# Inverse decays of the projections moved from VectorE to GpSimd, with a regrouped output norm and paced TensorE fillers, in a gated delta attention and top-k feed-forward kernel

## The chip, the cores and the metric

The kernel runs on the 8 NeuronCores of one Trainium2 chip, one program for all. Each core computes 128 of the 1024 output tokens; nothing is exchanged between cores. The time is device microseconds (us) of the slowest core. The engines are PE (TensorE), DVE (VectorE), ACT (ScalarE), POOL (GpSimd) and SP (SyncE, which issues all DMAs). All arithmetic is fp32, and a program-level matmul shows as two MATMUL records in the trace.

## The reference, cut to what matters

```python
q, k, v = silu(dwconv_causal(x @ W.T, 4 taps))      # 16 heads of 128, for each of Wq, Wk, Wv
a = sigmoid(x @ Wa.T + ba)                          # decay per head and channel
beta = sigmoid(x @ Wb.T + bb)
def step(St, (kt, qt, vt, at, bt)):                 # one token, per head, St is 128x128
    err = St kt - vt
    Sn  = at * St - (bt * err) kt^T
    return Sn, Sn qt
o = (out - mean) * rsqrt(var + 1e-5) * ln_g + ln_b  # per head
x = layernorm(x + (o * sigmoid(x @ Wg.T)) @ Wo.T)
z = x @ ternary(W_syn).T + b_syn                    # 1024 wide
hidden = where(z >= (102nd largest z), relu(z), 0)
x = layernorm(layernorm(x + hidden @ ternary(W_out).T + b_out) * gamma + beta)
...
```

## The kernel before, in words

Three stages follow each other. `project` (to about 131 us) forms q, k, v and the decays for 512 tokens, `recur` (to about 614 us) runs the recurrence in 16 chunks of 32 tokens, 8 leaves of 4 tokens each, and `finish` does the head norm, the gate, the output projection and the feed-forward. Every engine has its own instruction list in written order; semaphores order the engines against each other (`wait_ge` blocks the engine's queue, `then_inc` counts). Nothing is scheduled at run time.

**Projection.** Heads go in 4 groups of 4. `ORDER` gives the order of the 16 units of a group on PE: K0 V0 Q0, K1 V1 Q1, then the four decay units A0 to A3, then K2 V2 Q2 and K3 V3 Q3 (numbers within a group). A unit is two matmuls (L218). After unit Q of head h, PE runs `key_products(h - 2)` (L198), which waits until POOL has written the pair product `pr` of that head (L405). Below, kp(h) and pair(h) are these two of head h = 0 to 15. For each head ACT applies the last tap of K and V of the next head (L248), then SiLU of K and V (L264), then Q; after the first head of a group it does the exponentials of the four decay units (L283). DVE does the other taps (L305). The inverse decay of a head is ia = min(ex + 1, 1e8), 128x512, read contiguously from `ex` and written with a stride of four elements (L331): on DVE, two in the head with hh = 1 and two in the head with hh = 2 (hh is the head's number in its group).

POOL's loop over heads (`gpsimd` of `project`) begins each head h with pair(h - 1), which waits for SiLU of K of head h - 1. At hh = 0 it then does `values` of the group before, at hh = 1 `chunk_decays` of the group before, and at hh = 3 `products` (L395, which need the four inverse decays) and `output_decays` (L427 to L429). `recur` begins when the last group's `values` are there.

**The last chunk and the head norm.** The norm over the 128 channels of a head works on the four output chunks 0 to 3 (`EARLY` is 3, so chunks 0 to 2 are the early ones). A matmul by `norm` centres a chunk (L1585), ACT squares it and scales it by ln_g (L1604, L1600), one-column matmuls add up the squares (`variances`, L1595), ACT takes the root (L1611 and L1702), DVE the reciprocal (L1616), DVE spreads it on diagonal blocks (`diagonal`, L1619), PE multiplies ones by these (`scales`, L1636), and DVE scales and gates (L1741, L1746). In the last chunk of `recur` the early chunks are centred at leaves 3 to 5 and squared at leaves 4 to 6. After the recurrence PE does the 12 column sums of the early chunks, then 4 fillers (L1642, `keep_busy`: matmuls whose result nobody reads), then it centres chunk 3, whose values DVE finishes at L1344.

**The search.** After the feed-forward's first matmul (L1678) DVE looks for the 102nd largest value in rounds of `max` (L1792) and `match_replace` (L1798), each counting the semaphore `found`. PE has 40 fillers in one piece before the transposes of `hid` (L1686) and the last matmuls (L1691).

Of the kernel before, what the change touches and what calls it, by code (L numbers as in the profile page):

```python
# [20 lines left out]
ALU = mybir.AluOpType  # L21
ACT = mybir.ActivationFunctionType

P = 128
# [38 lines left out]
def project(nc, ctx, sem, parts, ps, din, scratch, keep, hooks):  # L63
# [224 lines left out]
    def vector(dve):  # L288
# [29 lines left out]
        def inverse_decays(h):  # L318

            hg, j = divmod(h, HG)  # L320
            par = hg % 2
            dve.wait_ge(sig["a_exp"], h + 1)
            if j == 0:
                dve.wait_ge(sig["zeroed"], 4)
                if 48 * (hg // 2 - 1) + 48 > 0:
                    dve.wait_ge(sig["stored"][par], 48 * (hg // 2 - 1) + 48)
                if 3 * (hg - 2) + 3 > 0:
                    dve.wait_ge(sig["vr"], 3 * (hg - 2) + 3)
                if hg - 1 > 0:
                    dve.wait_ge(sig["cio"], hg - 1)  # L330
            nc.vector.tensor_scalar(ia[par][:, :, 0, :, j], ex[h % HG][:, :].rearrange("p (m t) -> p m t", t=LEAF),  # L331
                                         1.0, IA_MAX, ALU.add, ALU.min).then_inc(sig["ia"], 1)

# [4 lines left out]
        for h in range(H):  # L338
            hg, hh = divmod(h, HG)
            dve.wait_ge(sig["y"], 3 * h + 1)  # L340
            tap(K, h, 2)
            dve.wait_ge(sig["y"], 3 * h + 2)
            tap(V, h, 2)
            dve.wait_ge(sig["tap"], 6 * h + 1)
            tap(K, h, 1)
            dve.wait_ge(sig["tap"], 6 * h + 2)
            tap(V, h, 1)
            dve.wait_ge(sig["tap"], 6 * h + 3)
            tap(K, h, 0)
            dve.wait_ge(sig["tap"], 6 * h + 4)  # L350
            tap(V, h, 0)
            dve.wait_ge(sig["y"], 3 * h + 3)
            tap(Q, h, 2)
            if h >= 2:
                partner_keys(h - 2)
            dve.wait_ge(sig["tap"], 6 * h + 5)
            tap(Q, h, 1)
            if hh in (1, 2):
                inverse_decays(HG * hg + 2 * hh - 2)
            dve.wait_ge(sig["tap"], 6 * h + 6)  # L360
            tap(Q, h, 0)
            if hh in (1, 2):
                inverse_decays(HG * hg + 2 * hh - 1)
            if hh == 0 and hg > 0:
                leaf_decays(hg - 1)
            if h == 2:
                masked_strengths()
# [24 lines left out]
    def gpsimd(pool):  # L392
# [6 lines left out]
        def pair_products(h):  # L399
            hg, hh = divmod(h, HG)  # L400
            par = hg % 2
            pool.wait_ge(sig["silu"], 3 * h + 1)
            if h - 1 > 0:
                pool.wait_ge(sig["g_mm"], h - 1)
            nc.gpsimd.tensor_tensor(pr[h % 2][:, :].rearrange("p (m t) -> p m t", m=STEPS), ke[par][:, :, 0, 0:LEAF:PAIR, hh],  # L405
                                         ke[par][:, :, 0, 1:LEAF:PAIR, hh], ALU.mult).then_inc(sig["pr"], 1)

# [40 lines left out]
        for h in range(H):  # L448
# [7 lines left out]
            if hh == 1 and hg > 0:  # L456
                chunk_decays(pool, hg - 1)
            if hh == 3:
# [110 lines left out]
def recur(nc, ctx, sem, parts, ps, din, scratch, keep, norms, hooks, start, first_stored, store_rest, stored):  # L569
# [250 lines left out]
    def tensor(pe):  # L820
# [135 lines left out]
        def extras(c, l):  # L956
# [57 lines left out]
            if last and 3 <= l < 2 + OUT_CHUNKS:  # L1014
# [5 lines left out]
                norms["centre"](pe, l - 3)  # L1020
            if l == LEAVES - 1 and not last:
# [509 lines left out]
def finish(nc, ctx, sem, parts, ps, din, scratch, out, keep, norms, tiles_free, values_free, start):  # L1531
# [45 lines left out]
    CENTRED, SCALES, VAR = (7, 4, 5, 2), (0, 1, 3, 6), 7  # L1577
    SPARE = 4
    flat = lambda c: oa[:, c, :, :].rearrange("p h t -> p (h t)")
# [10 lines left out]
    def variances(pe, chunks):  # L1590

        for c in chunks:
            for b in range(BLOCKS):
                i = BLOCKS * c + b
                mm = nc.tensor.matmul(ps[:, VAR, i:i + 1], squares(c)[:, P * b:P * b + P], ones[:, 0:1], start=True, stop=True)  # L1595
        mm.then_inc(sig["var_mm"], 1)

# [9 lines left out]
    norms.update(centre=centre, read=centred_read, squares=squared)  # L1607

    def root_first(act):
        act.wait_ge(sig["var_mm"], 1)  # L1610
        nc.scalar.activation(rs[:, 0:EARLY * BLOCKS], ps[:, VAR, 0:EARLY * BLOCKS], ACT.Sqrt, scale=1.0 / P, bias=eps).then_inc(sig["sd"], 1)  # L1611

    def diagonal(dve, tile, n, cols):
# [4 lines left out]
        k = cols.stop - cols.start  # L1618
        nc.vector.tensor_tensor(tile.rearrange("p (b i) -> p b i", i=P), ident[:, :].unsqueeze(1).broadcast_to([P, k, P]),  # L1619
                                     rs[:, cols].unsqueeze(2).broadcast_to([P, k, P]), ALU.mult).then_inc(sig["diag"], 1)  # L1620
# [11 lines left out]
    def tensor(pe):  # L1632
# [12 lines left out]
        pe.wait_ge(sig["sq"], EARLY)  # L1645
        variances(pe, range(EARLY))
        keep_busy(4, SCALES[0])
# [3 lines left out]
        for c in range(EARLY - 1):  # L1651
            scales(c)

        pe.wait_ge(sig["sd"], 1)
        pe.wait_ge(sig["sq"], EARLY + 1)
        variances(pe, [EARLY])
        scales(EARLY - 1)
        pe.wait_ge(sig["diag"], 2)
        scales(EARLY)
# [20 lines left out]
        keep_busy(40, SCALES[0])  # L1680
# [13 lines left out]
    def scalar(act):  # L1694
# [5 lines left out]
        act.wait_ge(sig["var_mm"], 2)  # L1700
# [22 lines left out]
    def vector(dve):  # L1723
# [24 lines left out]
        diagonal(dve, sq[:, :, :].rearrange("p c x -> p (c x)"), 0, slice(0, EARLY * BLOCKS))  # L1748
        scaled(0)
        scaled(1)  # L1750
        gated(0)
        diagonal(dve, sq_last[:, :], 1, slice(EARLY * BLOCKS, OUT_CHUNKS * BLOCKS))
        steps = 2
        gated(1)
        scaled(2)
        scaled(3)
        gated(2)
        gated(3)
# [191 lines left out]
```

## Time and profile before

| | us |
|---|---|
| median of 3 runs | 691.81 (691.47 to 692.9) |
| the profiled execution, whole | 690.82 |
| its span, first to last instruction of the slowest core (core 2) | 688.8 |
| spans of the 8 cores | 682.7 to 688.8 |

| engine | busy us | share of the span |
|---|---|---|
| PE | 610.4 | 89% |
| DVE | 507.4 | 74% |
| POOL | 389.1 | 56% |
| ACT | 296.8 | 43% |

The shares are means over three stages of different limits. The profile's 40 slices show DVE at 9 tenths only in places in the projection (first 131 us) and in the search near the end, PE at 9 or 8 tenths nearly everywhere, and a granted TensorE clock at or near full except in two of the last four slices, where it is 8 and 6 tenths.

### The profile page before, as it was taken

The page shows a single profiled execution, that of the slowest core. Times are in us where ns is not written, and L with a number is a line of the kernel's source. Part 1 is how long each engine was busy: PE and PEld are TensorE (multiplying, and loading weights), DVE is VectorE, ACT ScalarE, POOL GpSimd, SP SyncE. Part 2 cuts the span into 40 slices and gives each one's busy share as a digit, 9 for nine tenths or more (in the row PEclk, how much of TensorE's full clock was granted, in tenths as well). Part 3 has the DMA queues.
Part 4 walks back from the last instruction along what each step waited for, and adds up shares of the span by engine and source line. Part 5 has one row for each costly group of instructions (what it writes and reads, how often), then busy time and mean ns, then how long its engine had stood idle before and what let it go on. Part 6 is the DMA issues. An engine that isn't in the chain of part 4 may idle for free.

```text
span 688.8 us, 16528 instructions; the slowest of 8 cores (682.7 to 688.8 us)
## 1 busy us (share of the span) xinstructions
PE 610.4 (89%) x5982; PEld 440.2 (64%) x5982; DVE 507.4 (74%) x1303; ACT 296.8 (43%) x906; POOL 389.1 (56%) x477
## 2 busy tenths in 40 slices
PE   5979898799989989999999898989998989999954
PEld 2444444567868667687786776757675757678643
DVE  3598999875757867768677787776869687743594
ACT  2886786755735344433434343333333324120101
POOL 8083946743737477685776866845574839440000
PEclk9999999989999999999999999999999999989986
DMA  8149787776175362463634523324040300450000
GB/s 254 44 112 316 206 278 236 202 220 216 37 205 145 124 215 85 147 166 109 217 109 124 177 70 123 115 71 169 2 169 2 143 33 13 140 199 1 0 0 9
DMA packets 50484, 89.64 MB, mean 130 GB/s; under 512 B 3922, under 2 KB 32083, under 8 KB 48100
## 3 DMA queue, kind: packets, MB, share of 16 engines
q1 hardware_dynamic: 50404, 88.58, 40.9%
q8 instruction: 49, 0.80, 0.5%
q14 instruction: 31, 0.25, 0.1%
HBM read 63.40 MB, written 24.84 MB: 128 GB/s over the span
## 4 chain that ended last, share of the span: by engine, by line
PE 48%; issue 17%; POOL 15%; DVE 13%; ACT 3%; DMA 2%; SPq 1%; POOLq 0%; DVEq 0%; ACTq 0%
PE ps L856 16%; DVE p_gp L1233 5%; PE ps L851 4%; PE ps L898 4%; PE ps L218 2%; PE ps L836 2%; POOL p_pr L405 2%; PE ps L862 2%; DVE p_top L1792 2%; DVE p_zw L1798 2%; PE ps L880 2%; PE ps L921 2%; POOL p_vr L395 2%; POOL p_wd L1408 2%; POOL p_pq L1408 2%
## 5 line engine op out<-in xcount | busy, mean ns | idle before, releaser
L1408 POOL TENSOR_TENSOR p_wd<-p_wd,p_rows 128x128 f32<-128x128 f32 (+2 forms) x95 | 107.5, 1132 | 85.1 <-DVE p_wd L1233 82.7
L856 PE MATMUL ps<-p_wd,p_gp 128*128 128x128 f32 x672 | 112.2, 288 | 0.0
L218 PE MATMUL ps<-p_xT,p_w 128*128 128x512 f32 (+1 forms) x256 | 96.4, 531 | 11.5 <-DMA p_w<-wpack 8.0
L1233 DVE TENSOR_TENSOR p_gp<-ps,keep_mn 128x256 f32<-128x256 f32 x224 | 101.7, 490 | 3.6 <-PE ps L851 3.6
L1096 ACT ACTIVATE p_rows<-ps 128x128 f32<-128x128 f32 (+1 forms) x128 | 39.5, 309 | 143.8 <-PE ps L836 143.1
L856 PEld LDWEIGHTS ps<-p_wd,p_gp 128*128 128x128 f32 x672 | 89.3, 192 | 14.7 <-issue 10.3
L305 DVE SCALAR_TENSOR_TENSOR p_y<-ps,p_cw,p_y 128x511 f32<-128x511 f32 (+2 forms) x144 | 79.4, 603 | 14.0 <-ACT p_y L248 13.7
L218 PEld LDWEIGHTS ps<-p_xT,p_w 128*128 128x128 f32 x256 | 46.7, 196 | 62.2 <-issue 54.3
L1237 DVE SCALAR_TENSOR_TENSOR p_u<-ps,keep_sc,p_ru 128x128 f32<-128x128 f32 x128 | 44.6, 349 | 42.8 <-PE ps L856 41.3
L1408 POOL TENSOR_TENSOR p_state<-p_state,p_decay 128x512 f32<-128x512 f32 x56 | 72.1, 1288 | 0.0
L1237 DVE SCALAR_TENSOR_TENSOR p_first<-ps,keep_sc,p_rows 128x128 f32<-128x128 f32 x128 | 45.5, 355 | 30.8 <-PE ps L856 24.0
L856 PE MATMUL ps<-p_first,p_gp 128*128 128x128 f32 x256 | 55.4, 298 | 11.3 <-DVE p_first L1237 9.6
L1408 POOL TENSOR_TENSOR p_ru<-p_rows 128x128 f32<-128x128 f32 x127 | 61.8, 490 | 0.9 <-ACT p_kt L1096 0.9
L1096 ACT ACTIVATE p_cols<-p_ke 128x128 f32<-128x128 f32 x128 | 55.8, 436 | 3.1 <-DMA p_vr<-scratch_vr 3.1
L836 PE MATMUL ps<-keep_ident,p_cols 128*128 128x128 f32 x280 | 53.8, 282 | 3.8 <-DMA p_vr<-scratch_vr 2.0
L856 PE MATMUL ps<-p_u,p_gp 128*128 128x128 f32 x224 | 50.4, 307 | 5.1 <-DVE p_u L1237 5.1
L856 PEld LDWEIGHTS ps<-p_first,p_gp 128*128 128x128 f32 x256 | 39.1, 193 | 21.3 <-issue 19.1
L1454 POOL TENSOR_TENSOR p_pd<-p_pd,p_vr 128x320 f32<-128x320 f32 x15 | 13.0, 865 | 69.0 <-DVE p_pd L1233 69.0
L851 PE MATMUL ps<-p_kk,p_ke 128*32 128x128 f32 (+7 forms) x1024 | 43.4, 241 | 9.1 <-DVE p_gq L1233 4.8
L856 PEld LDWEIGHTS ps<-p_u,p_gp 128*128 128x128 f32 x224 | 35.3, 195 | 18.5 <-DVE p_u L1237 9.8
L405 POOL TENSOR_TENSOR p_pr<-p_ke 128x256 f32<-128x256 f32 x15 | 17.7, 1181 | 50.1 <-ACT p_ke L264 50.1
L1233 DVE TENSOR_TENSOR p_wd<-p_u,p_rows 128x128 f32<-128x128 f32 x111 | 44.5, 401 | 0.0
(201 smaller groups left out, 1243.3 us busy)
## 6 DMA issues: line engine op xcount, KB each, us to landing
p_decay<-scratch_ac SPq DMA_DIRECT2D x14, 1024.0 KB, 5.4
p_w<-wpack SPq DMA_DIRECT2D x16, 512.0 KB, 11.2
p_ia<-scratch_ia SPq DMA_DIRECT2D x14, 512.0 KB, 4.1
p_ke<-scratch_ke SPq DMA_DIRECT2D x14, 512.0 KB, 4.9
p_rows<-scratch_al SPq DMA_DIRECT2D x104, 64.0 KB
scratch_ia<-p_ia SPq DMA_DIRECT2D x2, 2048.0 KB, 9.6
scratch_ke<-p_ke SPq DMA_DIRECT2D x2, 2048.0 KB, 12.0
scratch_ia<-p_ia SPq DMA_DIRECT2D x2, 1792.0 KB, 7.3
```

The costliest lines, as they stand in the source:

```text
L218: mm = nc.tensor.matmul(ps[:, BANK[u], 0:n], w[hg % 2][:, what, k, hh, :], xT[:, k, lo:S], start=(k == 0), stop=(k == KT - 1))
L305: ins = nc.vector.scalar_tensor_tensor(out=out, in0=old, scalar=cw[:, h, at + k:at + k + 1], in1=out, op0=ALU.mult, op1=ALU.add)
L395: mul = lambda o, a, b: nc.gpsimd.tensor_tensor(o, a, b, ALU.mult)
L405: nc.gpsimd.tensor_tensor(pr[h % 2][:, :].rearrange("p (m t) -> p m t", m=STEPS), ke[par][:, :, 0, 0:LEAF:PAIR, hh], ke[par][:, :, 0, 1:LE ...
L836: mm = nc.tensor.transpose(ps[:, CT, i * P:(i + 1) * P], cols[:, m % 2, i, :], ident[:, :])
L851: mm = nc.tensor.matmul(ps[32 * q:32 * q + 32, GB, P * i:P * i + HG * width[s]], leaf_rows(ke[par], q, s), side(q), start=True, stop=True)
L856: return nc.tensor.matmul(out, lhsT, rhs, start=False, stop=True, skip_group_check=True)
L898: mm = nc.tensor.matmul(ps[:, DP[j], P * i:P * i + P], kt[c % 2][rws, HG * half + i, :], ur[rws, HG * half + i, :], start=True, stop=True)
L1096: copy = lambda o, i: nc.scalar.activation(o, i, ACT.Copy)
L1233: mul = lambda o, a, b: nc.vector.tensor_tensor(o, a, b, ALU.mult)
L1237: scaled = lambda o, a, m, b: nc.vector.scalar_tensor_tensor(out=o, in0=a, scalar=sc[:, m:m + 1], in1=b, op0=ALU.mult, op1=ALU.mult)
L1408: mul = lambda o, a, b: nc.gpsimd.tensor_tensor(o, a, b, ALU.mult)
```

## The change

Inverse decays: the function moves from DVE's list to POOL's, as a GpSimd `tensor_scalar` with the same operands; the first head of a group is done at hh = 1 after `chunk_decays`, the other three at hh = 2, after pair(h - 1) and ahead of the next head's pair. Head norm: the column sums of chunks 0 and 1 move into leaves 6 and 7 of the last chunk and write PSUM bank 4, those of chunk 2 stay right after the recurrence, the 4 fillers ahead of the last centring go, the diagonals are made and waited for chunk by chunk, and DVE's order of scaling and gating changes. Search: the 40 fillers become 3 and then 2 behind every second count of `found` (19 times), and 2 behind the last.

```diff
@@ project: vector
-        def inverse_decays(h):          # the same body stands in gpsimd below
-            ...
-            nc.vector.tensor_scalar(ia[par][:, :, 0, :, j], ex[h % HG][:, :].rearrange("p (m t) -> p m t", t=LEAF),
-                                         1.0, IA_MAX, ALU.add, ALU.min).then_inc(sig["ia"], 1)
...
-            if hh in (1, 2):
-                inverse_decays(HG * hg + 2 * hh - 2)
...
-            if hh in (1, 2):
-                inverse_decays(HG * hg + 2 * hh - 1)
@@ project: gpsimd
+        def inverse_decays(h):
+            hg, j = divmod(h, HG)
+            par = hg % 2
+            pool.wait_ge(sig["a_exp"], h + 1)
+            if j == 0:
+                ...
+            nc.gpsimd.tensor_scalar(ia[par][:, :, 0, :, j], ex[h % HG][:, :].rearrange("p (m t) -> p m t", t=LEAF),
+                                         1.0, IA_MAX, ALU.add, ALU.min).then_inc(sig["ia"], 1)
...
             if hh == 1 and hg > 0:
                 chunk_decays(pool, hg - 1)
+            if hh == 1:
+                inverse_decays(HG * hg)
+            if hh == 2:
+                for n in range(HG * hg + 1, HG * hg + HG):
+                    inverse_decays(n)
             if hh == 3:
                 products(hg)
@@ recur: tensor, extras(c, l)
                 norms["centre"](pe, l - 3)
+            if last and l >= 6:
+                if l == 6:
+                    pe.wait_ge(sig["pb_ev"], OUT_CHUNKS - 1)
+                norms["variances"](pe, l - 6)
@@ finish
+    CENTRED, SCALES, VAR, EARLY_VAR = (7, 4, 5, 2), (0, 1, 3, 6), 7, 4
+    FOUND = 2 * (ROUNDS_HI + ROUNDS_LO) - 2
...
+    def early_variances(pe, c):
+        pe.wait_ge(sig["sq"], max(c + 1, 2))
+        pe.wait_ge(sig["gained"], max(c + 1, 2))
+        variances(pe, [c])
...
-        pe.wait_ge(sig["sq"], EARLY)
-        variances(pe, range(EARLY))
-        keep_busy(4, SCALES[0])
+        early_variances(pe, EARLY - 1)
         start(pe)
         centre(pe, EARLY)
         pe.wait_ge(sig["diag"], 1)
-        for c in range(EARLY - 1):
-            scales(c)
-        pe.wait_ge(sig["sd"], 1)
+        scales(0)
         pe.wait_ge(sig["sq"], EARLY + 1)
         variances(pe, [EARLY])
-        scales(EARLY - 1)
-        pe.wait_ge(sig["diag"], 2)
-        scales(EARLY)
+        for c in range(1, EARLY + 1):
+            pe.wait_ge(sig["diag"], c + 1)
+            scales(c)
...
-        keep_busy(40, SCALES[0])
+        keep_busy(3, SCALES[0])
+        for n in range(1, FOUND, 2):
+            pe.wait_ge(sig["found"], n)
+            keep_busy(2, SCALES[0])
+        pe.wait_ge(sig["found"], FOUND)
+        keep_busy(2, SCALES[0])
@@ finish: vector
-        diagonal(dve, sq[:, :, :].rearrange("p c x -> p (c x)"), 0, slice(0, EARLY * BLOCKS))
+        inverted(dve, 0, slice(0, EARLY * BLOCKS))
+        for c in range(EARLY):
+            diagonal(dve, c)
         scaled(0)
+        gated(0)
         scaled(1)
-        gated(0)
-        diagonal(dve, sq_last[:, :], 1, slice(EARLY * BLOCKS, OUT_CHUNKS * BLOCKS))
+        inverted(dve, 1, slice(EARLY * BLOCKS, OUT_CHUNKS * BLOCKS))
         steps = 2
+        diagonal(dve, EARLY)
         gated(1)
         scaled(2)
-        scaled(3)
         gated(2)
-        gated(3)
+        scaled(EARLY)
+        gated(EARLY)
```

## Rows read from the trace of the kernel before

**Rows 1.** Windows, 93 to 120 us: PE, PEld, DVE, ACT, POOL busy, clock, DMA

```profile
93.00:120.00 27.00, 24.64 (x73) 12.40 (x72) 26.11 (x46) 20.93 (x31) 17.56 (x25) 1.00 0.74 236
```

**Rows 2.** Timeline of PE: start, duration, operation, count [idle before, releaser]

```profile
49.29 0.86 PE L198 MATMUL ps<-p_pr,p_nones 128*128 128x256 f32 x2 [2.38 <-POOL p_pr L405]
49.94 12.49 PE L218 MATMUL ps<-p_xT,p_w 128*128 128x512 f32 x28
...
78.06 0.70 PE L198 MATMUL ps<-p_pr,p_nones 128*128 128x256 f32 x2 [1.80 <-DVE p_y L305]
78.59 10.91 PE L218 MATMUL ps<-p_xT,p_w 128*128 128x512 f32 x28
...
105.18 0.70 PE L198 MATMUL ps<-p_pr,p_nones 128*128 128x256 f32 x2 [1.84 <-DVE p_y L305]
```

**Rows 3.** Timeline of ACT, projection

```profile
89.10 0.78 ACT L248 ACTIVATE p_y<-ps,p_cw 128x512 f32<-128x512 f32 x1 [0.94 <-PE ps L218]
...
94.93 1.22 ACT L264 ACTIVATE p_ke<-p_y 128x512 f32<-128x512 f32 x1
```

**Rows 4.** Timeline of POOL, projection

```profile
38.90 1.51 POOL L405 TENSOR_TENSOR p_pr<-p_ke 128x256 f32<-128x256 f32 x1 [2.61 <-ACT p_ke L264]
...
96.22 1.17 POOL L405 TENSOR_TENSOR p_pr<-p_ke 128x256 f32<-128x256 f32 x1 [2.62 <-ACT p_ke L264]
...
103.98 1.14 POOL L405 TENSOR_TENSOR p_pr<-p_ke 128x256 f32<-128x256 f32 x1
...
123.34 1.17 POOL L405 TENSOR_TENSOR p_pr<-p_ke 128x256 f32<-128x256 f32 x1 [2.63 <-ACT p_ke L264]
```

**Rows 5.** POOL's groups by form: count, busy us, mean ns

```profile
L405 POOL TENSOR_TENSOR p_pr<-p_ke 128x256 f32<-128x256 f32 x15 | 17.7, 1181 | 50.1 <-ACT p_ke L264 50.1
L394 POOL MEMSET p_ia<- 128x4096 f32 x2 | 7.0, 3512 | 0.3 <-POOLq L1941 0.3
L428 POOL TENSOR_SCALAR keep_cio<-p_ia 128x128 f32<-128x128 f32 x4 | 2.1, 536 | 0.0
L385 POOL TENSOR_SCALAR keep_dd<-keep_al 128x64 f32<-128x64 f32 x4 | 1.5, 377 | 0.1
L1408 POOL TENSOR_TENSOR p_pq<-p_pq,keep_al 128x256 f32<-128x256 f32 x4 | 2.7, 668 | 3.5 <-DVE p_pq L1234 3.5
```

**Rows 6.** Windows of PE alone: stretch, us, busy (instructions), granted clock, DMA share, GB/s

```profile
50.00:53.00 3.00, 3.00 (x5) 0.50 1.08 253
...
103.00:107.00 4.00, 2.16 (x8) 1.00 1.04 345
...
675.00:681.00 6.00, 5.79 (x17) 0.50 0.02 3
```

**Rows 7.** Timeline of PE and DVE, end of the recurrence and norm

```profile
618.08 3.76 PE L1642 MATMUL ps<-p_norm,keep_ident 128*128 128x256 f32 x8
621.63 1.78 PE L1585 MATMUL ps<-keep_oa,p_norm 128*128 128x512 f32 x2
625.03 0.95 PE L1595 MATMUL ps<-p_norm,p_sq_last 128*128 128x1 f32 x8
...
617.48 1.05 DVE L1344 SCALAR_TENSOR_TENSOR keep_oa<-p_pq,keep_cio 128x128 f32<-128x128 f32 x4
```

**Rows 8.** Chain of waits, last 60 us: start, us, what ended last

```profile
613.79 0.95 PE ps L904 x6
...
630.77 7.12 PE ps L1665 x32
...
666.91 0.70 DVE p_top L1792
...
667.64 0.76 DVE p_zw L1798 x2
...
674.40 0.76 DVE p_hid L1810
...
677.17 5.61 PE ps L1691 x16
```

More of the change, by code:

```diff
@@ L316, in partner_keys @@
                                          ps[:, KB[h % 2], 0:S // 2].rearrange("p (m t) -> p m t", m=STEPS), ALU.mult).then_inc(sig["ke"], 1)
-        def inverse_decays(h):
[L320 to L330, printed above, removed]
-            nc.vector.tensor_scalar(ia[par][:, :, 0, :, j], ex[h % HG][:, :].rearrange("p (m t) -> p m t", t=LEAF),
-                                         1.0, IA_MAX, ALU.add, ALU.min).then_inc(sig["ia"], 1)
         def leaf_decays(hg, part=slice(0, STEPS)):
@@ L406, in pair_products @@
                                          ke[par][:, :, 0, 1:LEAF:PAIR, hh], ALU.mult).then_inc(sig["pr"], 1)
+        def inverse_decays(h):
[3 more added lines that the diff above has]
+            if j == 0:
+                pool.wait_ge(sig["zeroed"], 4)
+                if 48 * (hg // 2 - 1) + 48 > 0:
+                    pool.wait_ge(sig["stored"][par], 48 * (hg // 2 - 1) + 48)
+                if 3 * (hg - 2) + 3 > 0:
+                    pool.wait_ge(sig["vr"], 3 * (hg - 2) + 3)
+                if hg - 1 > 0:
+                    pool.wait_ge(sig["cio"], hg - 1)
+            nc.gpsimd.tensor_scalar(ia[par][:, :, 0, :, j], ex[h % HG][:, :].rearrange("p (m t) -> p m t", t=LEAF),
+                                         1.0, IA_MAX, ALU.add, ALU.min).then_inc(sig["ia"], 1)
         def products(hg):
@@ L1574, in finish @@
     sig = signals(sem, "p3_", "norm_in loaded cent_mm sq gained var_mm sd diag rs_mm scaled gated attn x1 xt_mm xt_ev z_mm zp z_ev zr_ev xb found y1 hid ht_mm ht_ev out_mm var root step res out")
-    CENTRED, SCALES, VAR = (7, 4, 5, 2), (0, 1, 3, 6), 7
+    CENTRED, SCALES, VAR, EARLY_VAR = (7, 4, 5, 2), (0, 1, 3, 6), 7, 4
     SPARE = 4
+    FOUND = 2 * (ROUNDS_HI + ROUNDS_LO) - 2
     flat = lambda c: oa[:, c, :, :].rearrange("p h t -> p (h t)")
@@ L1594, in variances @@
                 i = BLOCKS * c + b
-                mm = nc.tensor.matmul(ps[:, VAR, i:i + 1], squares(c)[:, P * b:P * b + P], ones[:, 0:1], start=True, stop=True)
+                mm = nc.tensor.matmul(ps[:, VAR if c == EARLY else EARLY_VAR, i:i + 1], squares(c)[:, P * b:P * b + P], ones[:, 0:1], start=True, stop=True)
         mm.then_inc(sig["var_mm"], 1)
+    def early_variances(pe, c):
+        pe.wait_ge(sig["sq"], max(c + 1, 2))
+        pe.wait_ge(sig["gained"], max(c + 1, 2))
+        variances(pe, [c])
     def gained(c):
@@ L1605, in squared, with inverted @@
         gained(c)
-    norms.update(centre=centre, read=centred_read, squares=squared)
+    norms.update(variances=early_variances, centre=centre, read=centred_read, squares=squared)
     def root_first(act):
-        act.wait_ge(sig["var_mm"], 1)
-        nc.scalar.activation(rs[:, 0:EARLY * BLOCKS], ps[:, VAR, 0:EARLY * BLOCKS], ACT.Sqrt, scale=1.0 / P, bias=eps).then_inc(sig["sd"], 1)
-    def diagonal(dve, tile, n, cols):
+        act.wait_ge(sig["var_mm"], EARLY)
+        nc.scalar.activation(rs[:, 0:EARLY * BLOCKS], ps[:, EARLY_VAR, 0:EARLY * BLOCKS], ACT.Sqrt, scale=1.0 / P, bias=eps).then_inc(sig["sd"], 1)
+    def inverted(dve, n, cols):
         dve.wait_ge(sig["sd"], n + 1)
@@ L1617, in diagonal @@
         dve.wait_ge(sig["step"], n + 1)
-        k = cols.stop - cols.start
-        nc.vector.tensor_tensor(tile.rearrange("p (b i) -> p b i", i=P), ident[:, :].unsqueeze(1).broadcast_to([P, k, P]),
-                                     rs[:, cols].unsqueeze(2).broadcast_to([P, k, P]), ALU.mult).then_inc(sig["diag"], 1)
+    def diagonal(dve, c):
+        nc.vector.tensor_tensor(squares(c).rearrange("p (b i) -> p b i", i=P), ident[:, :].unsqueeze(1).broadcast_to([P, BLOCKS, P]),
+                                     rs[:, BLOCKS * c:BLOCKS * c + BLOCKS].unsqueeze(2).broadcast_to([P, BLOCKS, P]), ALU.mult).then_inc(sig["diag"], 1)
     def sync(sp):
@@ L1699, in scalar @@
         squared(act, EARLY)
-        act.wait_ge(sig["var_mm"], 2)
+        act.wait_ge(sig["var_mm"], EARLY + 1)
         cols = slice(EARLY * BLOCKS, OUT_CHUNKS * BLOCKS)
```

## The prediction

> **What bounds the kernel now.** I read the windows by engine first, then the timelines of PE, ACT and POOL through the projection, then the chain of waits at the end. In a middle group of the projection DVE is busy 26.11 of 27.00 us and POOL only 17.56 [rows 1], so a reader would take DVE for the bound and POOL for the engine with room. The timelines say something else. PE's kp(11) begins at 105.18, 0.06 us after POOL's pair(11) ends (103.98 + 1.14 = 105.12) [rows 2, 4]; the releaser printed there, DVE, is misleading, while at 49.29 the same wait is put down to POOL [rows 2]. From there the work goes round in a loop that DVE is not in:
>
> - PE, kp(7) at 78.06 and then the four A units, K10 and V10, until ACT can take V10 at 89.10 [rows 2, 3]: 11.04 us;
> - ACT without a stop from 89.10 to the end of SiLU of K10, 94.93 + 1.22 = 96.15 [rows 3]: 7.05 us;
> - POOL, pair(10) at 96.22, `products`, `output_decays`, pair(11) to 105.12 [rows 4]: 8.97 us with the hand-over.
>
> Together 27.06 us, which is the group's whole period (78.06 to 105.18 is 27.12 [rows 2]). DVE runs beside it, nearly full. POOL's room lies in one place of the loop: it sits idle for 2.61 to 2.63 us between pair(4g + 1) and pair(4g + 2), in each of the four groups g = 0 to 3 [rows 4], where the first, the third and the last of the four stand, because ACT is not there yet. The other long idle time of POOL, 6 to 8 us, lies ahead of pair(4g + 1).
>
> **The change part by part.**
>
> *Inverse decays.* DVE loses 16 instructions, and I price that gain at nothing: DVE is in none of the three terms, so what it saves turns into idle time. POOL gains 16. The first of each group goes behind `chunk_decays` into the long idle time and is free. The other three go exactly into the 2.62 us gap; queued behind them on POOL are pair(4g + 2), `products`, `output_decays` and pair(4g + 3), for which PE's kp(4g + 3) and with it the loop waits.
>
> How long is one? The trace has no 128x512 TENSOR_SCALAR on POOL. It has 128x64 at 377 ns and 128x128 at 536 ns [rows 5]: 2.48 ns per element, so 0.536 + 384 x 0.00248 = 1.49 us, less some 0.04 by which neighbours overlap: 1.45 us. From below: a memset of 4096 elements takes 3512 ns [rows 5], 0.86 ns per element, so 0.44 plus a fixed part of 0.2 (377 ns less 64 x 2.48) makes 0.64 us. From above: the result is written with a stride; pair products, whose two inputs are strided, take 1181 ns for 256 elements where plain ones take 668 [rows 5], 1.0 ns per element and strided stream, so 1.45 + 0.51 = 1.96 us. I take 1.45, as it is the same operation at two sizes.
>
> Three of them are 4.35 us and lengthen the loop by d = 4.35 - 2.62 = 1.73 us, once in each of four groups, the last time ahead of the `products` on which the recurrence's start hangs: **+6.9 us**. The DMAs that hang on `products` (store of ia, the load of the weights two groups on) shift with it.
>
> The Trainium skill says otherwise of the price: "GPSIMD Engine Reference", section 4.1 (Engine selection), calls one-input work on GpSimd roughly line-rate and only two-input work about twice as slow. The two TENSOR_SCALAR sizes in this trace do not agree (2.48 ns per element); by that rule one instruction would be near the lower bound, and it is the first rival below.
>
> *The clock behind a longer wait.* At 49.29 PE had been idle for 2.38 us, the clock was then at half (1.2 of 2.4 GHz) in the stretch from 50 to 53 us [rows 6], and the block of 28 records took 12.49 us. Where the wait was 1.80 us the same block took 10.91 [rows 2], and around the wait of 1.84 the clock stayed at full [rows 6]. With d the waits ahead of kp(7) and kp(11) become some 3.5 us, longer than the one that cost 1.58. The block is in the loop, so twice 1.58: **+3.2 us**. Bounds: 0 (the clock holds) and, if the first wait also gets a second slow stretch, some 1 us more.
>
> *Column sums and last centring.* Before, after the last recurrence matmuls end at 614.74 [rows 8], PE does 24 records of sums to 618.1, then 8 filler records at half clock (0.44 each) until 621.63 and only then centres chunk 3 [rows 7], though its values were ready at 617.48 + 1.05 = 618.53. Now two thirds of the sums move into leaves 6 and 7. Eight of them take 0.81 us (625.03 to the next operation at 625.84); at leaf 6 they stand ahead of the product that leaf 7 waits for, so +0.8; at leaf 7 they run in PE's wait, of which 0.2 is not covered. The values of chunk 3 are then ready at about 619.5, and centring starts there instead of at 621.63: 2.1 us earlier. What is late next is the chain behind it, in which DVE now makes three diagonals, scales and gates in turn, and PE has been idle or in one-column work for some 5 us, so the clock is at half, as it was behind the sums before. Working it down: centring (1.6 at half clock) to 621.2, `scales(0)` (8 records, 1.7 at half clock) to 622.9, sums of chunk 3 to 624.0, then the root, `scales(1)` to 624.9, and on DVE scaled(1), the reciprocal, diagonal 3, gated(1), scaled(2), gated(2), scaled(3), gated(3), seven steps of 0.6 to 0.7 us and one short one: about 629.8 against 630.77 for the output projection's start [rows 8]. **-0.9 us**; -2 if the clock rises 2 us sooner, +0.5 if the 10 filler records that follow `scales(3)` run at half clock.
>
> *Paced fillers.* Before, the 40 fillers end well before the search does, and the transposes and last matmuls run at half clock [rows 6]; the 16 records of the last product take 5.61 us [rows 8], 0.35 each, where the 32 of the output projection take 0.2225 each at full clock (7.12 / 32). Now PE gets 4 records, 0.89 us, in each single round of 1.52 us (666.91 to the end of the replace plus hand-over [rows 8]) and more in the double rounds. Around 105 us PE paused for a like part of the time, busy 2.16 of 4.00 us, and the clock stayed at full [rows 6]; I expect the same here. Then the last product takes 3.56 us (-2.05), and transposes and copies ahead of it begin it some 0.75 sooner: **-2.8 us**. Bounds: -0.7 if the clock falls in the pause ahead of the transposes, -2.9. The last two fillers end at about 674.6, ahead of `hid` at 674.40 + 0.76, so they hold up nothing.
>
> **Sum.** +6.9 + 3.2 - 0.9 - 2.8 = +6.4 us. On the profiled execution, 690.8 (span 688.8 and 2.0 around it), that is 697.2; the median of the runs shown, 691.8, is 1.0 above it. Forecast: **698.2 us**.
>
> **The rivals.**
>
> 1. *POOL is faster than its two rows say, and the gap hides the moved work (other side).* At the lower bound, 3 x 0.64 = 1.9 us fit into 2.62; the loop is unchanged, and only the two edits at the end count: 691.8 - 3.7 = 688.1. The point from which it decides: at 0.87 us per instruction d begins; at 1.18 d alone (12 x 1.18 - 10.5) eats the 3.7. For it: the read is contiguous, and POOL's memset is this fast. Against it: TENSOR_SCALAR grows by 2.48 ns per element.
> 2. *The gap nearly covers it.* At 1.1 us, d is 0.7: +2.7, one slow block +1.6, less 3.7: 692.4. For it: the rows of 4 elements in L385 and L428 may be dear in themselves.
> 3. *The strided write costs as much as a strided read.* At 1.96 us d is 3.3: +13.0 + 3.2 - 3.7 = +12.5, so 704.3. For it: pair products.
> 4. *The clock holds in the longer waits.* +6.9 - 3.7: 695.0. For it: the PE wait is broken in two, as kp(4g + 2) gets late too.
>
> **How the numbers follow.** Forecast 0.36, rivals 0.21, 0.16, 0.12, 0.15. A measurement of this kernel tells 0.2% (1.4 us) from no change. Faster: rival 1 and a fifth of rival 2, 0.24. Same: half of rival 2, 0.08. Slower: the rest, 0.68. The range from 687.0 to 703.5 takes in the lower bound of the POOL price with a full gain at the end, and leaves out rival 3 for the most part; the forecast's own range, slower alone, is 694 to 703.5.
>
> **What would show it.** The L331 operation on POOL: its mean, against 1.45 us. POOL's idle time ahead of pair(4g + 2): gone, and the pairs at hh = 2 behind the third inverse decay without a pause. kp(3), kp(7), kp(11): later by 1.7, 3.5 and 6.8 us; the block behind kp(7) at 12.5 instead of 10.9, with the clock at half. The recurrence's start 10 us later, DVE in the projection with more idle time than before. At the end: centring of chunk 3 about 2 us closer to the last recurrence matmul, the output projection about 1 us; a full clock through the search, and a last product of 3.6 us. The prediction is wrong if POOL's instruction is under 1 us, or if PE turns out not to wait for pair(4g + 3).

## The result

The changed kernel takes 710.96 us (median of 4 runs, 710.63 to 716.09) against 692.36 for the kernel before beside it: ratio 1.0255, 95% interval 1.02 to 1.031, slower. I had forecast 698.2 with a range from 687.0 to 703.5: the side was right, the size was not. Ratios leave out slow executions, in which cores of one die ran longer at a lower granted clock.

Where the time went is read by cutting every core's span at marks in the timelines: DVE's first 128x128 operation of the recurrence (its start; `p_z`, L1297 before), the start of the last six recurrence matmuls (L904 before), the first record of the output projection, the first `hid` operation, and the end of DVE's last operation (the end). Medians over the 8 cores, in us:

| | before | after | difference | forecast |
|---|---|---|---|---|
| recurrence starts | 130.65 | 149.07 | +18.4 | +10.1 |
| column sums inside the last two leaves | 0 | 0.93 | +0.9 | +1.0 |
| last recurrence matmuls to output projection | 16.93 | 15.62 | -1.3 here, +0.4 over all runs (below) | -1.9 |
| `hid` to the end | 12.29 | 10.12 | -2.2 | -2.8 |

The column sums and the line below them stand in the forecast with -0.9 together. Of the remaining 2.8 us of the 18.6, 1.7 are chunk 2 of the recurrence (30.9 against 29.2 at the median), whose length scatters from core to core and run to run, as will be seen; the rest has no one stage, as medians by stage do not add up to the time of the slowest core. So the loss is made before the recurrence starts. The windows of one group there [rows 1] show no engine full, in 32 us instead of 27 (columns as in rows 1: PE, PEld, DVE, ACT, POOL busy, clock, DMA):

```profile
98.00:130.00 32.00, 26.33 (x73) 13.43 (x72) 24.65 (x42) 20.80 (x31) 27.37 (x28) 0.95 0.69 224
```

The moved instruction in POOL's groups by form (busy us, mean ns; the idle time before it), where [rows 5] had none of that shape:

```profile
L401 POOL TENSOR_SCALAR p_ia<-p_ex 128x512 f32<-128x512 f32 x16 | 39.4, 2462 | 3.4 <-ACT p_ex L283 2.1
```

It takes 2.46 us; I had taken 1.45 and set 1.96 as the upper bound. POOL's timeline of core 1, the slowest, shows what that does in the place of the 2.62 us gap [rows 4]:

```profile
93.79 2.48 POOL L401 TENSOR_SCALAR p_ia<-p_ex 128x512 f32<-128x512 f32 x1
99.95 1.15 POOL L385 TENSOR_TENSOR p_pr<-p_ke 128x256 f32<-128x256 f32 x1 [3.68 <-ACT p_ke L264]
101.18 7.55 POOL L401 TENSOR_SCALAR p_ia<-p_ex 128x512 f32<-128x512 f32 x3
108.82 1.14 POOL L385 TENSOR_TENSOR p_pr<-p_ke 128x256 f32<-128x256 f32 x1
```

The first inverse decay is free (POOL idles 3.68 us behind it), the other three run from 101.18 until pair(10) at 108.82. They fill the gap and overrun it by 7.55 - 2.62 = 4.93 us, and the group grows from 27.06 to some 32.1 us. PE's timeline on the same core is the answer to [rows 2]:

```profile
110.01 1.22 PE L198 MATMUL ps<-p_pr,p_nones 128*128 128x256 f32 x2 [4.27 <-POOL p_pr L385]
111.02 5.26 PE L218 MATMUL ps<-p_xT,p_w 128*128 128x512 f32 x12
117.68 0.70 PE L198 MATMUL ps<-p_pr,p_nones 128*128 128x256 f32 x2 [1.40 <-POOL p_pr L385]
118.21 10.91 PE L218 MATMUL ps<-p_xT,p_w 128*128 128x512 f32 x28
```

The long wait now stands ahead of kp(10), not kp(11), and the block that pays with half clock is the 12 records behind it (5.26 instead of 4.04 to 4.15, at a granted clock of 0.51 from 110 to 113 us), while the A block that is in the loop (the four A units and K, V and Q of the head behind them, 28 records) runs at 10.91. The chain of waits (start, us, what ended last) puts the three inverse decays of each group on the path; the first is listed too, but with 3.65 us behind it in which POOL does nothing. Those of one group:

```profile
93.79 2.48 POOL p_ia L401
96.27 3.65 issue
...
101.18 2.49 POOL p_ia L401
103.75 2.46 POOL p_ia L401
106.29 2.45 POOL p_ia L401
...
125.89 2.47 POOL p_ia L401
```

From 93.79 to 125.89, one inverse decay to the same one a group later, is 32.1 us.

At the end, PE and DVE on core 1, for [rows 8]:

```profile
695.55 1.99 PE L1655 MATMUL ps<-p_norm,keep_ident 128*128 128x256 f32 x8 [0.39 <-DVE p_zw L1814]
697.48 0.69 PE L1694 MATMUL ps<-p_bout,p_norm 1*128 1x256 f32 x2
698.10 1.09 PE L1699 MATMUL ps<-keep_ident,p_hid 128*128 128x128 f32 x8
699.45 3.72 PE L1704 MATMUL ps<-p_wout,p_ht 128*128 128x256 f32 x16 [0.25 <-ACT p_ht L1732]
...
696.95 1.41 DVE L1826 SCALAR_TENSOR_TENSOR p_hid<-p_z,p_least,p_zr 128x512 f32<-128x512 f32 x2
```

Windows of PE alone over the search, core 1 (columns as in rows 6):

```profile
664.00:698.00 34.00, 29.07 (x99) 1.00 0.00 0
```

The clock holds (1.00, where it had been 0.50 behind the search [rows 6]): the last product takes 3.72 instead of 5.61 us. But the first half of `hid` is there at 696.95 + 0.71 = 697.66, and the transposes begin at 698.10: the four fillers behind the last two counts run from 695.55 without a pause and hold them up by 0.4 us.

### The profile page after: what moved, and what is told of

The parts are those of the page before. It is cut to its first block, busy times and chain, and to the rows that moved or that the text cites. A ratio compares the mean times of both kernels' runs of the same rounds, so it can differ in the third digit from the quotient of the medians.

```text
span 709.3 us, 16527 instructions; the slowest of 8 cores (702.3 to 709.3 us)
## 1 busy us (share of the span) xinstructions
PE 620.4 (87%) x5980; PEld 443.0 (62%) x5980; DVE 503.1 (71%) x1289; ACT 297.6 (42%) x906; POOL 427.1 (60%) x493
## 4 chain that ended last, share of the span: by engine, by line
PE 47%; POOL 18%; issue 15%; DVE 14%; ACT 2%; DMA 2%; SPq 1%; POOLq 0%; DVEq 0%; ACTq 0%
PE ps L857 17%; POOL p_ia L401 6%; DVE p_gp L1238 5%; PE ps L852 5%; PE ps L899 4%; POOL p_pr L385 2%; PE ps L863 2%; PE ps L837 2%; PE ps L881 2%; DVE p_zw L1814 2%; DVE p_top L1808 2%; PE ps L922 2%; POOL p_vr L375 2%; PE ps L868 2%; PE ps L218 1%
## 5 line engine op out<-in xcount | busy, mean ns | idle before, releaser
L218 PE MATMUL ps<-p_xT,p_w 128*128 128x512 f32 (+1 forms) x256 | 98.7, 540 | 9.2 <-DMA p_w<-wpack 8.1
L218 PEld LDWEIGHTS ps<-p_xT,p_w 128*128 128x128 f32 x256 | 48.3, 201 | 60.7 <-issue 54.6
L857 PEld LDWEIGHTS ps<-p_u,p_gp 128*128 128x128 f32 x224 | 35.5, 196 | 18.6 <-DVE p_u L1242 9.8
L248 ACT ACTIVATE p_y<-ps,p_cw 128x512 f32<-128x512 f32 (+1 forms) x48 | 30.8, 663 | 28.8 <-PE ps L218 28.8
```

The source lines that it names most:

```text
L218: mm = nc.tensor.matmul(ps[:, BANK[u], 0:n], w[hg % 2][:, what, k, hh, :], xT[:, k, lo:S], start=(k == 0), stop=(k == KT - 1))
L248: nc.scalar.activation(y[n % 6][:, 0:m], ps[:, bank(what, h), lo:lo + m], ACT.Identity, bias=cw[:, h, at + 4:at + 5], scale=cw[:, h, at + ...
L857: return nc.tensor.matmul(out, lhsT, rhs, start=False, stop=True, skip_group_check=True)
```

## The experiments

The theory to test (the gap theory): what lies in POOL's 2.62 us gap beyond 2.62 us lengthens each group by that much; VectorE's saved time is worth nothing; the price of 2.46 us is made of parts that I had not counted. Rivals: the edits at the end carry a part of the loss, or an instruction on GpSimd costs its time wherever it stands. The runs stood on several chips, which differed, some by more than the effects sought, so I read mostly the marks of the table above, which each run gives for eight cores.

**The two halves alone.** First the edits at the end, with the inverse decays given back to VectorE (the second line beside it is the same for 2 * hh - 1):

```diff
-            if hh == 1:
-                inverse_decays(HG * hg)              # gpsimd, and the three at hh == 2
...
+            if hh in (1, 2):
+                inverse_decays(HG * hg + 2 * hh - 2)  # vector, as in the kernel before
```

> The changed kernel with its inverse decays given back to VectorE, so the edits at the end stand alone. Gap theory (all of the 18.3 us by which the recurrence starts later comes from three GpSimd instructions in a 2.6 us gap): DVE's first z-operation back at 130.7 us; at the end the 2.2 us of the last product and 1.3 to 1.7 us of the tail remain won, 1.0 us of sums in leaves 6 and 7 lost: 689 to 690.5 us against 692.4, ratio 0.996 to 0.998. Rival (the edits at the end carry the 2.7 us by which chunk 2 of the recurrence was longer): 692 us or more, with chunk 2 still longer than before on most cores.

Measured: start 130.29 (median of cores), `hid` to the end 10.12, ratio 0.9986 (0.9932 to 1.004). The late start has gone with the inverse decays. But the gain at the end was smaller than I expected: last matmuls to output projection is 16.99 at the median (15.27 to 17.76), no better than before, and the ratio does not tell this kernel from the one before.

Then the kernel before with only the inverse decays moved:

> The kernel before with only the inverse decays moved to GpSimd. Gap theory: recurrence starts at 149.0 us (+18.3), everything behind it as before, so 710.5 to 711 us, ratio 1.026. If chunk 2 is longer because of the late projection, 713 us, ratio 1.03. Rival (the edits at the end share in the loss): 706 us or less.

Measured: start 149.18, as in the full change, ratio 1.0343 (1.0284 to 1.0402). On this chip cores 2 and 3 had a lower granted clock (0.937 and 0.930; 0.958 to 0.968 on the others) and started 5 us later still (154.6 and 153.7), which makes the total; the other six have spans of 703.2 to 707.8 us. The moved inverse decays carry the whole of the late start. Chunk 2 of the recurrence was not longer: its length scatters from 26.4 to 33.3 us over cores, with means of 29.42 us over the 24 core records with three inverse decays in the gap (the change, this run and the run with one operation below) and 29.25 over the 88 others; split by the norm, 29.36 over the 40 records with the changed one and 29.25 over the 72 with the norm as before. That rival fell: the longer chunk of the first comparison is scatter.

**What the instruction's price is made of.** GpSimd instructions on zeros, added in its first two idle stretches of the kernel before:

```diff
+                ts(k1[:, S:2 * S], src, 0.0, IA_MAX, ALU.add, ALU.min)            # L455: two operations, plain
...
+            ts(ia[1][:, :, 0, :, 0], rows, 0.0, IA_MAX, ALU.add, ALU.min)         # L458: two, strided result
...
+            ts(ia[1][:, :, 0, :, 2], rows, 0.0, None, ALU.add)                    # L460: one, strided result
...
+            ts(k1[:, 3 * S:4 * S], src, 0.0, None, ALU.add)                       # L462: one, plain
...
+            nc.gpsimd.tensor_tensor(k1[:, 6 * S:7 * S], src, src, ALU.mult)       # L465
```

> The kernel before with GpSimd instructions added in its first two idle stretches, on zeros, to price one 128x512 tensor_scalar in its parts: two operations or one, result strided or contiguous. If the second ALU operation doubles the price: two operations contiguous 2.4 to 2.5 us, one operation strided or contiguous 1.25 to 1.5 us, 256 elements with two operations 1.25 us. If the strided write is what is dear: two operations contiguous 1.45 us, one operation strided 2.4 us, one contiguous 1.25 to 1.5. The total may be up to 3 us longer, since some of the added work can reach past the idle stretch.

Measured, POOL's groups by form on core 0:

```profile
L459 POOL TENSOR_SCALAR p_ia<-p_ke 128x512 f32<-128x512 f32 x1 | 2.6, 2616 | 0.1
L458 POOL TENSOR_SCALAR p_ia<-p_ke 128x512 f32<-128x512 f32 x1 | 2.4, 2443 | 0.1
L460 POOL TENSOR_SCALAR p_ia<-p_ke 128x512 f32<-128x512 f32 x1 | 2.0, 2021 | 0.1
L455 POOL TENSOR_SCALAR p_ke<-p_ke 128x512 f32<-128x512 f32 x1 | 1.9, 1932 | 0.1
L462 POOL TENSOR_SCALAR p_ke<-p_ke 128x512 f32<-128x512 f32 x1 | 1.5, 1480 | 0.0
L465 POOL TENSOR_TENSOR p_ke<-p_ke 128x512 f32<-128x512 f32 x1 | 1.0, 1040 | 0.1
```

L459 is a second instance of L458. Neither of my two explanations was the whole: both parts count, and they add up. One operation with a plain result is 1.48 us, the second operation adds 0.45 (1.93), the strided result 0.54 (2.02), both together 0.96 (2.44; 1.14 in the second instance, and 0.98 by the mean of the 16 in the changed kernel).

**Fewer in the gap.** Three of a group's four ahead of pair(4g+1), where POOL has 6.2 us, and one in the gap:

```diff
             if hh == 1:
-                inverse_decays(HG * hg)
+                for n in range(HG * hg, HG * hg + 3):
+                    inverse_decays(n)
             if hh == 2:
-                for n in range(HG * hg + 1, HG * hg + HG):
-                    inverse_decays(n)
+                inverse_decays(HG * hg + 3)
```

> The changed kernel with three of a group's four GpSimd inverse decays ahead of pair(4g+1), where GpSimd idled 6.2 us, and one in the 2.6 us gap ahead of pair(4g+2). Gap theory: three take 7.5 us, so pair(4g+1) comes 1.3 us late, the fourth fits the gap but for that: the group lengthens by 0.5 to 1.3 us (GpSimd would be busy 17.56 + 4 x 2.46 = 27.4 of a 27.06 us period), the recurrence starts at 133 to 136 us, total 692 to 696 us. Rival (an instruction on GpSimd costs its time wherever it stands, as it would if VectorE and GpSimd slowed one another): start still near 149 us, total near 711 us.

Measured: start 133.80, ratio 1.0025 (0.998 to 1.0069). The same 16 instructions cost 3 us instead of 18, so an instruction costs by its place. POOL's timeline, core 4, and the windows of a group there:

```profile
86.36 7.54 POOL L401 TENSOR_SCALAR p_ia<-p_ex 128x512 f32<-128x512 f32 x3
93.98 1.14 POOL L385 TENSOR_TENSOR p_pr<-p_ke 128x256 f32<-128x256 f32 x1
95.20 2.46 POOL L401 TENSOR_SCALAR p_ia<-p_ex 128x512 f32<-128x512 f32 x1
97.75 1.16 POOL L385 TENSOR_TENSOR p_pr<-p_ke 128x256 f32<-128x256 f32 x1
```

```profile
85.00:113.00 28.00, 24.10 (x72) 12.38 (x71) 25.57 (x44) 20.68 (x30) 27.00 (x27) 1.00 0.77 242
```

Both gaps are full, the group is 28.55 us (pair(9) at 93.98 to pair(13) at 122.53), and POOL, busy 27.00 of 28.00 us, is now the bound: four instructions of 2.46 us don't fit beside its 17.56 us [rows 1] in 27.06, wherever they stand.

**Shorter in the gap.** The upper limit is left out, so the instruction has one operation:

```diff
-                                         1.0, IA_MAX, ALU.add, ALU.min).then_inc(sig["ia"], 1)
+                                         1.0, None, ALU.add).then_inc(sig["ia"], 1)
```

> The changed kernel without the upper limit of the inverse decays (the min is left out), so GpSimd's instruction has one operation and a strided result: 2.02 us by the priced forms, three take 6.1 us and overrun the 2.62 us gap by 3.5. Gap theory: start at 130.4 + 18.6 x 3.5 / 4.93 = 143.6 us. Rival (the start is set by the changed order on GpSimd, or by the moved semaphores, and not by the length of the three): start still at 149 us.

Measured: 2.06 us per instruction, three take 5.82, the overrun is 3.2, and the start comes at 142.57; by the rule of the expectation with the measured overrun, 130.4 + 18.6 x 3.2 / 4.93 = 142.5. The start follows the length of the three. They stand in the gap of the third group, POOL, core 0, as

```profile
99.28 5.82 POOL L401 TENSOR_SCALAR p_ia<-p_ex 128x512 f32<-128x512 f32 x3
```

**Next to nothing in the gap, VectorE relieved.**

```diff
-            nc.gpsimd.tensor_scalar(ia[par][:, :, 0, :, j], ex[h % HG][:, :].rearrange("p (m t) -> p m t", t=LEAF),
+            nc.gpsimd.tensor_scalar(ia[par][:, 0:1, 0, :, j], ex[h % HG][:, 0:LEAF].rearrange("p (m t) -> p m t", t=LEAF),
```

> The changed kernel with each inverse decay on GpSimd cut to 4 of its 512 columns (the rest of the inverse decays is left at 1, so the state is not the reference's), so VectorE is relieved and GpSimd carries next to nothing. Gap theory, in which VectorE is in no term of the projection's loop: the recurrence starts as before, 130 to 131 us. Rival (the projection waits for VectorE, 26.1 of 27.0 us busy per group, and its 16 instructions of 0.65 us were worth moving): start up to 10 us earlier, 120 to 125 us.

Measured: start 130.66, as before; the three slivers take 0.86 us of the gap. The windows of core 0, same stretch as [rows 1]:

```profile
93.00:120.00 27.00, 24.37 (x73) 12.46 (x72) 24.60 (x42) 20.77 (x31) 18.55 (x28) 1.00 0.65 208
```

VectorE is relieved (24.60 us; 26.11 in [rows 1], 26.25 on core 0 before) and nothing comes of it. With VectorE's time free of charge the move would still have won nothing at this place.

**The fillers alone, without the late two.** The kernel before with the paced fillers, less those behind the last count (the diff is against the fillers of the change):

```diff
         for n in range(1, FOUND, 2):
             pe.wait_ge(sig["found"], n)
             keep_busy(2, SCALES[0])
-        pe.wait_ge(sig["found"], FOUND)
-        keep_busy(2, SCALES[0])
```

> The kernel before with the paced fillers alone, and without the two behind the last count, which ended 0.4 to 0.5 us after hid was ready. If only those fillers delay the transposes: stretch from hid to the end 9.6 to 9.8 us against 10.12 with them and 12.2 before, start and recurrence as before, total 2.4 us below before. If TensorE's clock falls in the pause that they leave: last product back at 5.6 us, stretch 11 to 12 us.

Measured: `hid` to the end 9.78 us on all cores, against 10.12 in the change and 12.29 before; ratio 0.9955 (0.9899 to 1.0011), medians 691.3 against 693.8. PE on core 1:

```profile
677.47 0.69 PE L1685 MATMUL ps<-p_bout,p_norm 1*128 1x256 f32 x2
678.61 1.32 PE L1690 MATMUL ps<-keep_ident,p_hid 128*128 128x128 f32 x8 [0.45 <-DVE p_hid L1814]
679.95 3.72 PE L1695 MATMUL ps<-p_wout,p_ht 128*128 128x256 f32 x16
```

PE waits 0.45 us for `hid` and the clock holds over that pause (granted 1.00 from 676.5 to 684 us). The stage is worth 2.5 us; the interval of the totals still takes in no change.

**Taking work out of the loop.** If the loop is PE 11.04, ACT 7.05 and POOL 8.97, it must shorten when something leaves POOL's part. The trimmed fillers, and `output_decays` behind pair(4g+3):

```diff
             if hh == 0 and hg > 0:
+                output_decays(hg - 1)
                 values(hg - 1)
...
             if hh == 3:
                 products(hg)
-                if hg + 1 < GROUPS:
-                    output_decays(hg)
```

> The kernel before with the trimmed fillers, and on GpSimd the four small output_decays instructions (1.7 us a group) moved behind pair(4g+3), out of the loop. Loop theory (11.04 on PE, 7.05 on ACT, 8.97 on GpSimd): the loop shortens by up to 1.7 us until VectorE (26.1 us busy of 27.06) binds, so 0.9 us a group; recurrence starts at 127 to 128 us instead of 130.4, total 5 to 6 us below before. Rival (the loop is not what sets the period; VectorE does): start at 130 us, total as with the fillers alone.

Measured: start 125.85 at the median (124.7 to 126.5 on six cores; 136.0 and 135.2 on cores 6 and 7, with a granted clock of 0.95), 5 us earlier rather than the 3 that I expected; total ratio 0.9839 (0.9768 to 0.991). Repeated on another chip:

> The kernel e9 (trimmed fillers, late output decays) beside e12, so that both are compared on one chip: start near 125.4 us and 6 to 8 us below the kernel before, if what the first run of it showed is the kernel's and not that chip's.

Measured: start 125.75, ratio 0.9897 (0.9822 to 0.9973). Windows and PE there, core 0:

```profile
92.00:118.00 26.00, 23.79 (x78) 12.30 (x77) 25.93 (x46) 20.82 (x31) 17.53 (x25) 1.00 0.77 239
```

```profile
47.59 10.97 PE L218 MATMUL ps<-p_xT,p_w 128*128 128x512 f32 x28
...
98.75 0.70 PE L198 MATMUL ps<-p_pr,p_nones 128*128 128x256 f32 x2 [0.26 <-POOL p_pr L405]
99.79 10.98 PE L218 MATMUL ps<-p_xT,p_w 128*128 128x512 f32 x28 [0.34 <-DVE p_y L305]
```

The wait for pair(11) [rows 2: 1.84 us] is down to 0.26, the group is 26.1 us (kp(7) at 72.67 to kp(11) at 98.75), and now VectorE, busy 25.93 of 26.00, looks like the bound: it has no pause in this group. Some 1.5 of the 5 us are not the loop but the clock: the first A block, 12.4 to 12.6 us on every core before (12.49 in [rows 2]), takes 10.94 to 10.98 here. The remaining 3.4 us are what I expected (2.4 to 3.4). That VectorE has no pause is where the idea of the change could pay, so two more runs moved two inverse decays of each group to POOL, ahead of pair(4g+1), and one of them moved pair(4g+3) as well. In these and the last run both engines count the inverse decays, so ACT's exponentials wait for all four of the group before:

```diff
             if hh == 1:                               # gpsimd
+                inverse_decays(HG * hg)
+                inverse_decays(HG * hg + 1)
...
+            if hg + 1 < GROUPS:                       # in products, second run only
+                pair_products(HG * hg + 3)
```

> The kernel with trimmed fillers and late output decays, and now the first two inverse decays of each group on GpSimd ahead of pair(4g+1), where it idles 5.2 us; the other two stay on VectorE. Two take 4.9 us and fit. If VectorE (25.93 us busy of a 26.0 us group there) is now what binds, it falls to 24.6 and the loop (27.06 - 1.7 = 25.4 us) binds next: start 0.6 us a group earlier, 123 to 124 us instead of 125.4, total 2 us less. Rival (VectorE still binds nothing): start unchanged at 125.4.

> As the one before, and pair(4g+3) on GpSimd also ahead of the j4 and j3 products (2.5 us), so that TensorE's wait for it comes 2 us sooner. If GpSimd's part of the loop is what binds there, the group falls from 25.4 to VectorE's 24.6 us: start 120 to 122 us. Rival (something else binds at 25.4, or VectorE's reciprocal, which waits for j4, comes late by 1.2 us and takes it back): start as in the run before, within 0.5 us.

Measured: on cores 0, 1, 4 and 5 starts of 124.6 to 127.0 in the first run and 124.2 to 126.6 in the second, as in e9 and not the 123 to 124 and 120 to 122 expected; the other four, at a lower granted clock on that chip (0.961 to 0.971), started at 130.1 to 135.1. Ratios 0.9957 (0.9924 to 0.999) and 0.9951 (0.9927 to 0.9976). POOL's pair(9) to pair(13) is 26.1 us in both, on core 0: the group did not shorten. I expected VectorE's busy time to be the bound, and the group did not follow it: VectorE, which had no pause in e9, now has two a group. The first run, core 0:

```profile
84.28 3.37 DVE L305 SCALAR_TENSOR_TENSOR p_y<-ps,p_cw,p_y 128x511 f32<-128x511 f32 x5 [0.28 <-ACT p_y L248]
87.92 0.35 DVE L305 SCALAR_TENSOR_TENSOR p_y<-ps,p_cw,p_y 128x128 f32<-128x128 f32 x1 [0.27 <-ACT p_y L248]
...
110.36 3.37 DVE L305 SCALAR_TENSOR_TENSOR p_y<-ps,p_cw,p_y 128x511 f32<-128x511 f32 x5 [0.28 <-ACT p_y L248]
```

It waits for ACT around the place where the two instructions had stood, and from 87.92 on it runs to 110.08 without a pause, with the two inverse decays that it kept in that stretch. What was taken away had become a pause; what may hold the group is the unbroken part. So the other two went:

```diff
             if hh == 1:                               # gpsimd; vector keeps the first two, at hh == 1
+                inverse_decays(HG * hg + 2)
+                inverse_decays(HG * hg + 3)
```

> The kernel with trimmed fillers and late output decays, and the third and fourth inverse decay of each group on GpSimd ahead of pair(4g+1), so that what leaves VectorE leaves the stretch in which it runs without a pause (its part at hh = 2; in the run e10 the two at hh = 1 went, a 26.1 us group stayed, and VectorE showed idle time at hh = 1). They take 4.9 us behind the exponentials and push pair(4g+1) by some 0.9 us, which the 2.6 us gap absorbs. If VectorE's unbroken stretch is what holds the group at 26.1 us, the group falls by up to 0.7 us, and the recurrence starts 1.5 to 2.5 us earlier than with e9. Rival (TensorE, 24.9 of 26 us busy, or its waits for freed banks hold it): start within 0.5 us of e9.

Measured: start 124.37 (e9 beside it 125.75), 682.9 us against 692.4, ratio 0.9846 (0.9802 to 0.989). POOL, core 0:

```profile
81.45 5.38 POOL L421 TENSOR_SCALAR p_ia<-p_ex 128x512 f32<-128x512 f32 x2
86.91 1.14 POOL L405 TENSOR_TENSOR p_pr<-p_ke 128x256 f32<-128x256 f32 x1
89.81 1.16 POOL L405 TENSOR_TENSOR p_pr<-p_ke 128x256 f32<-128x256 f32 x1 [1.76 <-ACT p_ke L264]
...
112.47 1.14 POOL L405 TENSOR_TENSOR p_pr<-p_ke 128x256 f32<-128x256 f32 x1
```

From 86.91 to 112.47 the group is 25.56 us, 0.55 less than in e9, and the gap still has 1.76 us left. The start gained 1.4 us, just under the 1.5 to 2.5 expected, and more than the 0.5 that the rival allowed. The windows of that group, core 0:

```profile
86.90:112.50 25.60, 24.71 (x75) 12.66 (x74) 25.43 (x44) 20.93 (x32) 22.95 (x27) 1.00 0.77 249
```

VectorE, busy 25.43 of 25.60 us, is again without a pause, so its work seems to hold the group at 25.56 us as it did in e9 at 26.1; that is read from the rows, no run took more from it. This version is some 1.5% faster than the kernel before.

## Why the prediction was wrong, point by point

*The loop, and VectorE's saving at nothing: right.* The slivers left the start at 130.66 with VectorE relieved; three doses in the gap (0.86, 5.82 and 7.55 us) gave starts of 130.66, 142.57 and 149.07; taking 1.7 us out of POOL's part moved it to 125.8, of which 1.5 us are the clock in the first A block and the rest what I expected with VectorE stopping the gain at 0.9 us a group. The nothing holds only while the loop is the longer: once it was shortened, two inverse decays less on VectorE brought the start from 125.75 to 124.37.

*The price of one instruction: this is the step that failed.* "I take 1.45, as it is the same operation at two sizes": it is not. The two rows of [rows 5] are one operation each, and the moved instruction has two, `add` and `min`. For one operation with a plain result, 1.45 was right (1.48 measured). The strided result I had priced at 0.51 (0.54 measured) but kept for the upper bound and for rival 3, though the instruction plainly writes with a stride; the second operation (0.45) stood in no bound, so the true 2.46 lay above my 1.96. With 7.55 us instead of 4.35 in the gap, d is 4.93 instead of 1.73: 4 x 3.2 = 12.8 us more.

*The clock behind the longer wait: it did not come.* I put +3.2. I had the long wait ahead of kp(4g+3), but three instructions ahead of pair(4g+2) make kp(4g+2) wait first, so the wait was broken in two (4.27 and 1.40 us), as rival 4 said. The slow stretch fell on the 12 records behind kp(4g+2), beside POOL's `products`, and all A blocks ran at 10.91, the one that had taken 12.49 [rows 2] too: -1.6 instead of +3.2. Sum for the start: 10.1 + 12.8 - 4.8 = 18.1, measured 18.4. The two misses went opposite ways; that 4.8 of the 12.8 us came back was luck for the forecast, which had the broken wait only as rival 4.

*Column sums and last centring: forecast -0.9 with the sums, no gain found.* The sums cost what I said (0.82 us at leaf 6, below, and a little at leaf 7), and the centring did come 2.2 us closer to the last leaf (641.04 - 634.24 = 6.80 us behind the first of the last leaf's L905 records on core 1, 9.04 before on core 2). What failed is the chain behind it. PE after the change, on core 1 and, for the last of these rows, on core 2:

```profile
632.12 0.95 PE L1601 MATMUL ps<-p_norm,p_sq 128*128 128x1 f32 x8
632.94 0.47 PE L857 MATMUL ps<-p_u,p_gp 128*128 128x128 f32 x2
...
634.24 0.60 PE L905 MATMUL ps<-p_gq,p_u 128*128 128x256 f32 x2
...
641.04 2.07 PE L1591 MATMUL ps<-keep_oa,p_norm 128*128 128x512 f32 x2 [2.42 <-DVE keep_oa L1349]
...
646.18 3.54 PE L1649 MATMUL ps<-p_sq,p_norm 128*128 128x128 f32 x16
```

```profile
645.27 2.03 PE L1649 MATMUL ps<-p_sq,p_norm 128*128 128x128 f32 x16
```

The same 16 records take 3.54 us on one core and 2.03 on the other. Windows of PE alone, 636 to 650 us (columns as in rows 6), core 1 and then core 2:

```profile
636.00:650.00 14.00, 11.47 (x48) 0.52 0.00 1
```

```profile
636.00:650.00 14.00, 10.12 (x65) 0.88 0.00 1
```

With PE idle ahead of the centring, 2.42 us on core 1 and 3.18 on core 2, the stage behind it runs nearly whole at half clock on core 1 and mostly at full on core 2, so the longer idle time did not bring the lower clock. Over all profiled executions the stretch from the last recurrence matmuls to the output projection is 15.75 us on the mean of 72 core records with the norm as before (nearly all 14.4, 15.3 or 16.9) and 16.17 on 40 with the changed one (15.20 to 17.87). The -1.3 of the table above is within that scatter; with the 0.9 us of sums the edit costs about 1.3 us on the mean. No run made this edit alone, and that the clock is the cause is read from these rows, not tested.

*Paced fillers: right in kind, 0.6 us short.* The clock held and the last product fell to 3.72 (I said 3.56). "They hold up nothing" was wrong: they cost 0.34 us (10.12 against 9.78 without them).

*The rivals.* Rival 1, POOL near its lower bound, was furthest off. The Trainium skill, "GPSIMD Engine Reference", section 4.1 (Engine selection), calls one-input work roughly line-rate and two-input work about twice as slow. The priced forms disagree: one input and one operation takes 1480 ns for 512 columns, the product of two operands 1040 (of one tile with itself) to 1290. The same page of the Trainium skill, section 7 (Performance pitfalls for Q7 kernels), puts the price of a read with a step of more than 8 bytes at about half as much again. Here it is a write, with a step of 16 bytes, and it takes 2021 against 1480 ns, 37% more. Rival 3 had the strided write, rival 4 the clock; the price that counted was in none.

## What to carry to other kernels

An engine with idle time has room only in the gaps between what others wait for: price a moved instruction against the very gap, and look for the loop that goes round through several engines, none of which need be full. Take a price only from rows that agree in form, that is in the number of operations and in the strides of operands and result, not just in name and size; where none agrees, add the known parts and leave the upper bound open by one more. What paid here was to move small work that nobody waits for behind the instruction that the loop waits for.

## What was not expected of the hardware

On GpSimd a `tensor_scalar` of 512 fp32 columns costs 1.48 us, 0.45 more for a second ALU operation and 0.54 more for a result with a stride of 16 bytes, and these add up; DVE does the whole instruction in 0.64 us (mean of the 16 before). TensorE, busy 29.07 of 34.00 us in the search and 1.13 in each 1.52 us of its last rounds, kept the full granted clock, and, without the late fillers, through a pause of 0.45 us behind it.
